# One pass for the closing batch statistics, with shifts on GpSimd

### What is the reference?

```python
y = x + core                                   # core: sum over two experts of gate * expert row
mean = jnp.mean(y, axis=0)
var = jnp.mean((y - mean) ** 2, axis=0)
y = (y - mean) * jax.lax.rsqrt(var + BN_EPS) * gamma + beta
out = _layernorm(feats + y, axis=-1)           # feats: the layer's input
```

### What does the change do?

The rows are shifted by the mean of group 0 (`pilot`), so that sums and sums of squares can be taken as the groups are combined. DVE shifts groups 0 and 1, GpSimd the groups 2 to 6 of `acc` before the expert rows are added into them. PE takes the sums and the sums of squares of a group one behind the other. The variance is the mean square less the square of the mean of the shifted rows. Group 0 has that mean subtracted by DVE; for the groups 1 to 6 GpSimd adds `shift` = -mean * scale to `xs` while the last loop runs. `sq` and four new rows of 256 lie in the space of the experts' buffers.

```diff
+        sq = arena[:, 0:2 * TG * D].rearrange("p (b t d) -> p b t d", b=2, t=TG)
+        pilot, rest, mean2, shift = [arena[:, 2 * TG * D + a * D:2 * TG * D + (a + 1) * D] for a in range(4)]
...
             pool.sem_inc(xtra_all, 1)
+
+            pool.wait_ge(pilot_ready, 1)
+            for g in range(2, NB):
+                yv = acc[:, g * TG:(g + 1) * TG, 0:D]
+                pool.tensor_tensor(yv, yv, pilot.unsqueeze(1).to_broadcast([P, TG, D]), ALU.subtract).then_inc(pool_shifted, 1)
+            pool.wait_ge(shift_ready, 1)
+            for g in range(1, NB):
+                xv = xs[:, g * TG:(g + 1) * TG, :]
+                pool.tensor_tensor(xv, xv, shift.unsqueeze(1).to_broadcast([P, TG, D]), ALU.add).then_inc(xs_shifted, 1)
...
             for g in range(NB):
-                act.wait_ge(centered, g + 1)
+                act.wait_ge(centered if g < 2 else combined, g + 1)
...
             for g in range(NB):
                 dve.wait_ge(y2_in[g % 2], 16 * TOPK * (g // 2 + 1))
+                if g >= 2:
+                    dve.wait_ge(pool_shifted, g - 1)
...
                 last.then_inc(combined, 1)
+                if g == 1:
+                    dve.wait_ge(pilot_mm, 1)
+                    dve.tensor_scalar(pilot, banks[2][:, 0:D], 1.0 / (TG * P), None, ALU.mult)
+                    dve.drain().then_inc(pilot_ready, 1)
+                    for b in range(2):
+                        yv = acc[:, b * TG:(b + 1) * TG, 0:D]
+                        dve.tensor_tensor(yv, yv, pilot.unsqueeze(1).to_broadcast([P, TG, D]), ALU.subtract).then_inc(centered, 1)
+                    dve.scalar_tensor_tensor(rest, pilot, -float(TG * P), banks[2][:, 0:D], ALU.mult, ALU.add)
 
             dve.wait_ge(mean_mm, 1)
-            dve.tensor_scalar(mean[:, :], banks[0][:, 0:D], 1.0 / N, None, ALU.mult)
-            dve.drain()
-            for g in range(NB):
-                yv = acc[:, g * TG:(g + 1) * TG, 0:D]
-                dve.tensor_tensor(yv, yv, mean[:, :].unsqueeze(1).to_broadcast([P, TG, D]), ALU.subtract).then_inc(centered, 1)
+            dve.tensor_tensor(mean[:, :], banks[0][:, 0:D], rest, ALU.add)
+            dve.drain()
+            dve.tensor_scalar(mean[:, :], mean[:, :], 1.0 / N, None, ALU.mult)
+            dve.drain()
+            dve.tensor_tensor(mean2, mean[:, :], mean[:, :], ALU.mult)
+            dve.drain()
+            dve.tensor_scalar(mean2, mean2, -BN_EPS, None, ALU.add)
+            dve.wait_ge(squared, 1)
+            y0 = acc[:, 0:TG, 0:D]
+            dve.tensor_tensor(y0, y0, mean[:, :].unsqueeze(1).to_broadcast([P, TG, D]), ALU.subtract)
+            dve.drain()
             dve.wait_ge(var_mm, 1)
-            dve.tensor_scalar(var[:, :], banks[1][:, 0:D], 1.0 / N, BN_EPS, ALU.mult, ALU.add).then_inc(var_ready, 1)
+            dve.scalar_tensor_tensor(var[:, :], banks[1][:, 0:D], 1.0 / N, mean2, ALU.mult, ALU.subtract).then_inc(var_ready, 1)
...
+            dve.scalar_tensor_tensor(shift, mean[:, :], -1.0, scale[:, :], ALU.mult, ALU.mult).then_inc(shift_ready, 1)
...
+                if g:
+                    dve.wait_ge(xs_shifted, g)
                 dve.tensor_tensor(yv, yv, xs[:, g * TG:(g + 1) * TG, :], ALU.add)
...
+            def sums(bank, rows, g, first):
+                for t in range(TG):
+                    tile = g * TG + t
+                    last = pe.matmul(bank[:, 0:D], (ones_last if tile == NT - 1 else ones)[:, :], rows(t),
+                                     start=first and t == 0, stop=t == TG - 1 and (g == NB - 1 or bank is banks[2]))
+                return last
             for g in range(NB):
                 pe.wait_ge(combined, g + 1)
-                for t in range(TG):
-                    tile = g * TG + t
-                    last = pe.matmul(banks[0][:, 0:D], (ones_last if tile == NT - 1 else ones)[:, :], acc[:, tile, 0:D],
-                                     start=tile == 0, stop=tile == NT - 1)
-            last.then_inc(mean_mm, 1)
-            for g in range(NB):
-                pe.wait_ge(squared, g + 1)
-                for t in range(TG):
-                    tile = g * TG + t
-                    last = pe.matmul(banks[1][:, 0:D], (ones_last if tile == NT - 1 else ones)[:, :], sq[:, g % 2, t, :],
-                                     start=tile == 0, stop=tile == NT - 1)
-                last.then_inc(sq_used, 1)
+                if g == 0:
+                    sums(banks[2], lambda t: acc[:, t, 0:D], 0, True).then_inc(pilot_mm, 1)
+                    continue
+                if g == 1:
+                    pe.wait_ge(centered, 2)
+                last = sums(banks[0], lambda t: acc[:, g * TG + t, 0:D], g, g == 1)
+                if g == NB - 1:
+                    last.then_inc(mean_mm, 1)
+                for b in [0, 1] if g == 1 else [g]:
+                    pe.wait_ge(squared, b + 1)
+                    sums(banks[1], lambda t: sq[:, b % 2, t, :], b, b == 0).then_inc(sq_used, 1)
             pe.drain().then_inc(var_mm, 1)
```

More of the change, by code:

```diff
@@ L170, in graph_moe_kernel @@
         ybuf = stage[:, 0:4 * TG * D].rearrange("p (b k t d) -> p b k t d", b=2, k=TOPK, t=TG)
-        sq = stage[:, 0:2 * TG * D].rearrange("p (b t d) -> p b t d", b=2, t=TG)
         arena = ring_low[:, :, :, :].rearrange("p a b c -> p (a b c)")
@@ L264, in graph_moe_kernel @@
                                                                  sem("squared"), sem("sq_used"), sem("var_mm"))
+        pilot_mm, pilot_ready, pool_shifted, shift_ready, xs_shifted = (sem("pilot_mm"), sem("pilot_ready"), sem("pool_shifted"),
+                                                                        sem("shift_ready"), sem("xs_shifted"))
         var_ready, var_sqrt, lnvar_ready, lnvar_sqrt = sem("var_ready"), sem("var_sqrt"), sem("lnvar_ready"), sem("lnvar_sqrt")
```

### What does the profiler show before the change?

One profiled execution on the slowest core, in us unless ns is written; L12 is line 12 of the kernel. 1 busy time (PEld: TensorE's weight loads), 2 busy tenths in 40 slices (PEclk: granted clock), 3 DMA queues, 4 the chain that ended last, 5 costly groups with the idle time before them and its releaser, 6 DMA issues.

```text
span 4266.7 us, 56174 instructions
## 1 busy us (share of the span) xinstructions
PE 2153.5 (50%) x9468; PEld 1749.8 (41%) x9515; DVE 1225.9 (29%) x3115; ACT 411.7 (10%) x1206; POOL 1852.9 (43%) x1938
## 2 busy tenths in 40 slices
PE   8722223332344433444445444555566577787852
PEld 8622222322333323333334333444444466666741
DVE  9801111111122221222222223233333531222147
ACT  2000000000000000000000001011111111111203
POOL 0064444444444444445444454444444165555520
PEclk5566666666667666777777777777777789899976
DMA  6132222222222222222222222222222144444451
GB/s 205 62 95 62 60 59 62 67 65 63 71 70 72 67 64 61 67 66 74 69 71 66 64 75 63 68 67 72 73 73 66 49 134 137 145 153 151 151 173 60
DMA packets 211683, 361.85 MB, mean 85 GB/s; under 512 B 46696, under 2 KB 133558, under 8 KB 211534
## 3 DMA queue, kind: packets, MB, share of 16 engines
q0 software_dynamic: 92112, 226.49, 18.0%
q1 hardware_dynamic: 110266, 126.48, 9.1%
q10 hardware_dynamic: 9156, 7.48, 0.5%
HBM read 327.93 MB, written 57.52 MB: 90 GB/s over the span
## 4 chain that ended last, share of the span: by engine, by line
SPq 38%; issue 32%; PE 11%; another core or an unknown queue 7%; DVE 5%; DMA 3%; DVEq 2%; ACT 1%; ACTq 0%; PEld 0%; POOL 0%; PEldq 0%; POOLq 0%
SPq L420 25%; SPq L290 8%; SPq L417 4%; PE bank L1440 2%; PE bank L1403 2%; PE bank L1250 2%; PE bank L1391 1%; PE bank L1385 1%; DMA row_buf<-table 1%; DMA stage<-y 1%; DMA rng<-in_src_dram 1%; PE bank L1270 1%; DVE stage L851 1%; DVE acc L1168 0%
## 5 line engine op out<-in xcount | busy, mean ns | idle before, releaser
L516 POOL DMA_INDIRECT stage<-table,ring_idx x739 | 698.4, 945 | 1038.3 <-ACT ring_idx L638 736.0
L516 POOL DMA_INDIRECT ring<-table,ring_idx x792 | 748.9, 946 | 625.2 <-issue 231.4
L1270 PE MATMUL bank<-stage 128*128 128x257 f32 x1030 | 315.4, 472 | 733.3 <-ACT stage L702 602.9
L1270 PEld LDWEIGHTS bank<-stage 128*128 128x128 f32 x1030 | 246.3, 245 | 795.1 <-issue 660.8
L1270 PE MATMUL bank<-ring,hot 128*128 128x257 f32 x1056 | 305.0, 452 | 203.5 <-DVE hot L937 182.4
L1060 DVE TENSOR_TENSOR acc<-acc,bank 128x257 f32 x196 | 83.0, 423 | 978.0 <-remote 402.3
L1270 PEld LDWEIGHTS bank<-ring,hot 128*128 128x128 f32 x1056 | 240.0, 232 | 259.6 <-DVE hot L937 150.3
L551 POOL DMA_INDIRECT y<-ring,slots x192 | 197.9, 1031 | 202.2 <-DVE ring L1141 154.7
L1287 PE MATMUL bank<-ident,mS 128*128 128x128 f32 x98 | 29.8, 400 | 493.0 <-ACT mS L644 488.1
L1270 PE MATMUL bank<-stage,hot 128*128 128x257 f32 x512 | 150.5, 458 | 164.8 <-issue 96.6
L1287 PEld LDWEIGHTS bank<-ident,mS 128*128 128x128 f32 x98 | 12.8, 183 | 521.4 <-ACT mS L644 515.6
(11 more groups left out here) (236 smaller groups left out, 3130.6 us busy)
## 6 DMA issues: line engine op xcount, KB each, us to landing
stage<-in_L_gnn_w_dram SPq DMA_DIRECT2D x128, 512.0 KB
row_buf<-table SPq DMA_DIRECT2D x3072, 1.0 KB
stage<-table ACTq DMA_DIRECT2D x1024, 1.0 KB
ring<-table,ring_idx POOLq DMA_INDIRECT x792
y<-zeros SPq DMA_DIRECT2D x49, 256.0 KB, 2.1
stage<-y SPq DMA_DIRECT2D x14, 896.0 KB, 7.1
stage<-table,ring_idx POOLq DMA_INDIRECT x739
stage<-in_L_gnn_b_dram SPq DMA_DIRECT2D x64, 128.0 KB
```

The costliest lines, as they stand in the source:

```text
L516: pool.indirect_dma_start(out=ring(q)[:, j, 0:D], out_offset=None, in_=table[:, :], in_offset=bass.IndirectOffsetOnAxis(ap=ring_idx[:, q, ...
L1270: last = pe.matmul(bank[:, 0:D + 1], hots[:, j, :], ring(q)[:, j, :], start=j == 0, stop=j == n - 1)
```

### How long did it take before?

| | |
|---|---|
| time, median of 3 runs | 4269.09 us (4267.61 to 4276.04) |
| time of the profiled execution | 4268.5 us |
| its span | 4266.7 us |
| busy: PE, DVE, ACT, POOL | 2153.5, 1225.9, 411.7, 1852.9 us |
| mean granted TensorE clock | 0.724 of full speed |

### What was predicted before the run?

The closing was taken as one chain, with GpSimd's and DVE's two-input passes likelier taking turns. Scaling 7 us earlier and 12 us added in the last loop gave about 4274; predicted 4272 us, range 4246 to 4286.

### Faster or slower?

Change in run time: +0.22%.

The changed kernel took 4275.75 us (median of 30 runs, 4259.76 to 4293.36), the kernel before 4264.86 us (median of 31, 4256.41 to 4281.28). The ratio is 1.0022, 95% interval [1.0013, 1.0031]: slower by 9.4 us, 5.5 to 13.2 (the two medians lie 10.9 us apart). The forecast was 4272 us.

The account below looks back on a forecast made before the run.

Parts of the forecast that it names:

- The passes take turns rather than run side by side: In the closing, GpSimd's and DVE's two-input passes were held likelier to alternate than to run at once; chance 0.6.
- A pass takes 4 us: One GpSimd pass over 1792 elements, two inputs and one output: 1.6 to 4.8 us, taken as 4.
- Combining ends 19 us later and the first scaling starts 7 us earlier: From 4118.8 both engines' times add to 54 us: combining ends at 4173 (before: 4154.2), sums 4181, scaling 4187.
- In the last loop half of GpSimd's 24 us hides behind the statistics and the small steps: Six GpSimd additions beside the last loop: about half of 24 us hidden by statistics and small steps, 12 us added.
- The sum, +5, and 4272 us: Whole kernel: 7 us gained before scaling, 12 us added in the last loop, about 4274; 4272 us predicted.
- The likeliest outcome named, within 0.2% (0.37): Whole kernel against before: within 0.2% chance 0.37, faster by more 0.34, slower by more 0.29.
- The way to the faster side, 21 us, if nothing disturbs: In the closing, GpSimd and DVE passes do not disturb each other: scaling starts near 4173, 21 us gained, kernel 4248 us.

### Why was the prediction right, and which term was off?

The kernel took 4275.75 us and the forecast was 4272, inside its range. The main cause of the loss: GpSimd's eleven shift passes and DVE's instructions with two inputs in SBUF took turns, so that most passes of 3.6 us stood in DVE's way. The closing, from the first load of expert rows to the end, took 167.9 us before and 175.0 after the change; with the passes left out it took 144.7. The single pass over the rows, shifts not counted, was thus worth 23.2 us, and the shift passes cost 30.3.

1. *The passes take turns rather than run side by side (chance 0.6).* Right. Made on data that nobody needs, with DVE waiting for none of them, the passes left the closing at 173.7 us; replaced by memsets that kept GpSimd busy as long, with all of DVE's waits kept, it was 146.1. So it is neither waiting for results nor GpSimd being busy. What is left is that both engines read SBUF; a GpSimd instruction with a single input was not tried. The Trainium skill, "SBUF — State Buffer", section "SBUF: two separate sides", states an exclusive lock between a DVE instruction with two SBUF inputs and a GpSimd instruction that reads SBUF; these runs agree, a 128x7 instruction of 0.17 us having waited up to 3.67 us.

2. *A pass takes 4 us, from one to three times the memset's time per element.* It took 3.6 us at its shortest, 2.2 times. The Trainium skill, "GPSIMD Engine Reference", section 3.1, gives a rate by which it would be 3.9 us, an estimate; the measured one is shorter.

3. *Combining ends 19 us later and the first scaling starts 7 us earlier.* 18.4 us later (counted from the first load) and 8.7 us earlier. The five passes, 18 us alone, ran while DVE was never idle, and cost nearly their whole time: with the passes left out the combining ended 17.0 us sooner. Adding both engines' own times was the right way to size this stretch. From the end of combining to the first scaling 14 us were forecast and 12.5 measured; PE's last sums ran at the full granted clock, 12 matmuls in 2.86 us against 5.49 before. (Two inputs of this sum lie in rows that the forecast does not show: the 4.8 us for 14 matmuls is the 4.75 of an earlier group, and its start, 4118.8, is the end of the second group's combining, 4118.26 in the trace, with about 0.5 us of pilot work.)

4. *In the last loop half of GpSimd's 24 us hides behind the statistics and the small steps, 12 us are added.* This is the term that was mis-sized: 15.8 us were added, by passes of about 22 us. Two of the six passes hid behind the statistics; the other four stood in DVE's way. Two of these stretched large additions from 2.03 to 5.62 us. The other two met the small steps, which the forecast had counted as cover: between the statistics of a group and its next pass DVE works on 128x7 elements with two inputs, and two such instructions of 0.17 us waited 3.6 us each, 7.2 us in all, as much as the large additions. With the passes cut into tiles of 256 elements such an instruction took 0.6 us at most and the loop lost 9.9 us, but many more of them waited.

5. *The sum, +5, and 4272 us.* The closing grew by 7.1 us in the trace, the kernel by 9.4 us (5.5 to 13.2). The last loop added 3.8 us more than forecast and the earlier scaling took 1.7 back. That 4272 lies within 4 us of 4275.75 is in part luck: it stood only 3 us above the 4269.09 us measured for the kernel before, and more runs put that kernel at 4264.86, so as a difference the forecast was 3 and the measurement 9.4. The likeliest outcome named, within 0.2% (0.37), was missed by little: 0.22%, interval 0.13 to 0.31%, which does not tell the two classes apart.

6. *The way to the faster side, 21 us, if nothing disturbs.* It did not come, but its size held: without the passes the closing was 23.2 us shorter than before, with memsets in their place 21.9.

The division of the work is thus what failed, not the one-pass statistics. DVE does such a pass in 2.02 us; with all shifts given to it the closing took 161.4 us, less than with GpSimd's help and less than before. As a time of the whole kernel this last gain is not shown (ratio 0.9988, interval up to 1.0003).

### What carries over to other kernels?

Before work goes from VectorE to GpSimd, ask what VectorE does meanwhile: if both read tiles from SBUF and VectorE's instructions have two SBUF inputs, add GpSimd's time to VectorE's instead of laying them side by side (here 30.3 of 40 us were added), and compare 3.6 us of GpSimd with 2.0 us of VectorE for the same pass. Count the small two-input instructions too, for each can wait for a whole long one. If GpSimd must do the work, shorter instructions can help: cut into seven, the passes cost 8.6 us less by the trace. A second pass over data on the last chain is worth removing, but count what replaces it: 23.2 us of closing without the shifts became 6.5 with them on VectorE and a loss of 7.1 with them on GpSimd.

### What did the runs show of the hardware?

- The turns are per instruction and alternate: with 1792 elements each, two DVE subtractions (3.96 us for both without GpSimd's passes) took 5.44 and 5.48 us beside GpSimd, and GpSimd's passes 3.6 us when first and up to 5.8 when they had to wait for a DVE instruction of 2.0.
- A GpSimd memset left two-input DVE instructions at their length (2025 to 2027 ns in all seven) but held a one-input tensor_scalar of 128x7 for up to 1.36 us instead of 0.17, about one memset of 1.48 us. Beside GpSimd's two-input instructions on one tile another one-input instruction of 128x7 took 0.61 us instead of 0.17, while the statistics, with one input too, kept 2.38 us for seven. So two inputs are not the only mark of an instruction that can be held up; what sets these apart no run shows.
- A GpSimd two-input pass took 3.60 us for 7 x 256 elements and 3.68 us at least for 13 x 128, fewer elements in more rows; for one row of 256 it took 0.63 us at least.
- Before the change, with PE waiting for each combined group, its granted clock was on average between 0.66 and 0.96 of full speed in the stretches from 4112.6 to 4160 us, and 0.66 in the last of them, from 4150 us on. In the changed kernel it was 0.75 from 4150 to 4160 us, 0.90 in the next 10 us, in which PE was busy throughout, and 1.00 from 4170 us on.
